# Issuing the two row scores of a pair behind one wait

## The edit

The wait on `rowscore_used`, the count of finished row maxima, is made once for a pair, ahead of its first row score, and it asks for both of the maxima before it. `i` is the tile of the group, and `i % 2` its bank.

```diff
                 for i in tiles:
                     if i == 0:
                         pe.wait_ge(operands_in[g], 16 * DMAS_IN * (p + 1 + gg // NG))
-                    wait(pe, rowscore_used, (NG * p + gg) * HG * T + i - 1)
+                    if i % 2 == 0:
+                        wait(pe, rowscore_used, (NG * p + gg) * HG * T + i)
                     h, qt, e = 2 * g + i // GS, i % GS // 2, i % 2
                     rows = side(e, ROWS)
                     pe.matmul(rowscore[:, e, :], q_op[batch][rows, FORM_A, h, P * qt:P * qt + P],
```

## The program it belongs to

```python
def attention(x):                            # 16 heads of 8 features, b 8, s 512, d 128
    q, k, v = x @ W_q, x @ W_k, x @ W_v
    latent_kv = (k + v) @ W_down_kv
    k_rec, v_rec = heads(latent_kv @ W_up_k), heads(latent_kv @ W_up_v)
    scores = einsum('bhqd,bhkd->bhqk', heads(q), k_rec) / sqrt(d)
    scores = scores * exp(-0.01 * abs(t[:, None] - t[None, :]))
    return merge(softmax(scores) @ v_rec) @ W_o

x = x + layernorm(attention(layernorm(x)))
x = x + layernorm(ffn(layernorm(x)))         # (silu(x @ gate) * (x @ up)) @ down, hidden 384
```

## Where the time went without the edit

| | before |
|---|---|
| time, median of 3 runs | 695.35 us (682.25 to 699.98) |
| the profiled execution | 682.67 us, span 680.9 us |
| TensorE matmul busy | 547.9 us (80%) |
| VectorE busy | 522.6 us (77%) |
| ScalarE busy | 359.3 us (53%) |
| GpSimd busy | 336.5 us (49%) |
| row scores, line 447, 512 matmuls | 157.8 us busy, 414 ns mean of one |
| row maxima, line 715, 512 | 336.1 us busy, 685 ns mean of one |
| chain that ended last, by engine | PE 47%, DVE 24%, issue 10%, POOL 7% |

### Its profile

How to read it: one execution, slowest core, us unless ns; L and a number is a source line. 1 busy time by engine, 2 the same in 40 slices (tenths; PEclk the granted TensorE clock), 3 DMA queues, 4 the chain that set the end, 5 groups by cost and what they waited for, 6 DMA issues and landing times.

```text
span 680.9 us, 13451 instructions
## 1 busy us (share of the span) xinstructions
PE 547.9 (80%) x4048; PEld 231.8 (34%) x4048; DVE 522.6 (77%) x1751; ACT 359.3 (53%) x444; POOL 336.5 (49%) x356
## 2 busy tenths in 40 slices
PE   3246888789898879987996979987998899889825
PEld 1121332343243324432343424442344234333322
DVE  1438888997699859987796859997698889997334
ACT  2321365665555646554654646564655475647611
POOL 6020237046936496366926397357924541464241
PEclk9995698997899979998897989999898899989958
DMA  3685425360425333350426324360425220000000
GB/s 80 200 185 186 111 50 177 92 132 8 141 96 127 64 99 122 96 111 2 141 97 126 65 49 141 103 133 3 141 97 121 53 49 3 24 13 2 16 16 16
DMA packets 55502, 59.39 MB, mean 87 GB/s; under 512 B 7753, under 2 KB 42697, under 8 KB 55433
## 3 DMA queue, kind: packets, MB, share of 16 engines
q1 hardware_dynamic: 54872, 56.69, 32.0%
q0 software_dynamic: 560, 1.84, 0.9%
HBM read 30.26 MB, written 27.26 MB: 84 GB/s over the span
## 4 chain that ended last, share of the span: by engine, by line
PE 47%; DVE 24%; issue 10%; POOL 7%; ACT 4%; SPq 3%; DMA 2%; DVEq 1%; POOLq 0%; ACTq 0%
PE o_acc L457 12%; DVE max_junk L715 12%; PE rowscore L447 10%; PE work L519 5%; PE work L482 3%; PE work L523 3%; DVE stats L677 3%; PE score L413 3%; PE work L498 2%; POOL x_res L839 2%; SPq L305 2%; DVE score L705 2%; PE score L433 2%; POOL forms L283 2%; ACT probs L592 2%
## 5 line engine op out<-in xcount | busy, mean ns | idle before, releaser
L715 DVE CUSTOM_DVE_ANT_0 max_junk<-rowscore,fix_row 128x512 bf16<-128x512 f32 x512 | 336.1, 685 | 59.7 <-PE rowscore L447 56.1
L592 ACT ACTIVATE probs<-score 128x1024 f32<-128x1024 f32 x256 | 262.1, 1024 | 216.0 <-PE score L433 215.1
L447 PE MATMUL rowscore<-k_op,q_op 48*128 48x512 bf16 x512 | 157.8, 414 | 44.2 <-DVE row_max L715 41.1
L457 PE MATMUL o_acc<-probs,v_op 128*32 128x512 f32 x960 | 137.0, 645 | 0.0
L705 DVE TENSOR_TENSOR score<-score,fix_key 128x256 f32<-128x256 f32 x256 | 109.3, 427 | 19.8 <-PE score L422 19.6
L833 POOL TENSOR_TENSOR rstd<-rstd,minus_half 128x4 f32<-128x4 f32 x32 | 33.1, 1034 | 169.5 <-DVE rstd L698 169.4
L447 PEld LDWEIGHTS rowscore<-k_op,q_op 48*128 48x128 bf16 x512 | 39.1, 94 | 209.4 <-DVE row_max L715 145.3
L413 PE MATMUL score<-q_op,k_op 51*128 51x256 bf16 (+2 forms) x384 | 65.0, 290 | 23.1 <-DMA q_op<-neg_max 18.8
L859 POOL CAST neg_max<-max_rest 16x128 bf16<-16x128 f32 x32 | 9.0, 281 | 130.5 <-DVE max_rest L738 130.5
L422 PE MATMUL score<-q_op,k_op 48*128 48x128 bf16 x512 | 72.9, 226 | 0.0
L433 PE MATMUL score<-q_op,shift_rows 51*128 51x128 bf16 x512 | 66.3, 227 | 7.5 <-DVE score L705 7.5
(11 more groups left out here) (117 smaller groups left out, 650.7 us busy)
## 6 DMA issues: line engine op xcount, KB each, us to landing
qk_rows<-parts SPq DMA_DIRECT2D x32, 384.0 KB, 3.2
q_op<-qk_rows SPq DMA_DIRECT2D x64, 192.0 KB, 3.7
k_op<-qk_rows SPq DMA_DIRECT2D x64, 192.0 KB, 4.7
qk_rows<-parts SPq DMA_DIRECT2D x32, 256.0 KB, 3.2
qk_rows<-parts SPq DMA_DIRECT2D x32, 128.0 KB, 3.0
q_op<-neg_max SPq DMA_DIRECT2D x192, 4.0 KB
x_in<-L_attn_x SPq DMA_DIRECT2D x8, 256.0 KB, 2.7
x_res<-L_attn_x SPq DMA_DIRECT2D x8, 256.0 KB, 4.7
```

The costliest lines, as they stand in the source:

```text
L447: pe.matmul(rowscore[:, e, :], q_op[batch][rows, FORM_A, h, P * qt:P * qt + P], k_op[batch][rows, KEY_A, h, :], start=True, stop=True).the ...
L457: mm = pe.matmul(o_acc[32 * i:32 * i + 32, :], v_op[par][:, kt, g * HG + i, :], probs[:, (n + i // 2) % 4, i % 2, :], start=kt == 0, stop= ...
L592: nc.scalar.activation(probs[:, n % 4], score[:, n % 2], ACT.Exp, scale=SCORE_SCALE).then_inc(exp_done, 1)
L715: nc.vector.tensor_tensor_reduce(out=max_junk[:, e, :], in0=rowscore[:, e, :], in1=fix_row[:, first:first + S], scale=1.0, scalar=-3.0e38, ...
```

## Measured

Change in run time: +4.0%.

The changed kernel takes 713.0 us (median of 4 runs, 709.23 to 717.7), against 692.24 us for the kernel before (median of 4 runs beside it, 682.25 to 699.98). The ratio is 1.040, 95% interval 1.026 to 1.054: slower. The ratio leaves out runs of the kernel before that lay over 1.5% above its fastest, so it compares a mean of 713.2 us with one of 685.7 us, which is why it is larger than the 20.8 us between the medians.

A forecast was written before the change was run, and what follows sets the result against it. TensorE and VectorE pace each other in attention, with VectorE the one waited for in most slots. 125 pairs at 0.37 us give 46 us, less a quarter 35, less 10 us 25: 720 us, between 702 and 742.

The forecast's parts named there:

- the end of the pair of row scores: TensorE, attention stage: two row scores issued together run side by side, both done in 0.39 us, so the end doesn't move.
- 0.37 us in a slot: VectorE, from fix to next maximum: 0.71 us in place of 0.34 where the row scores stood apart, 0.37 us more.
- About half of the 256 pairs: Row scores on TensorE: 157.8 us busy, between 212 all apart and 106 all paired, so 125 pairs stood apart; 46 us.
- A quarter of the slots: Slots where VectorE reads a job between fix and maximum: a quarter off the 46 us, which leaves 35.
- 10 us more: Slots where other waits (exponentials, the DMA of the maxima) absorb the delay: 10 us off the 35, which gives 25.
- The way to no slowdown: TensorE's long jobs hide the delay in the next slot's wait for TensorE: 693 us; chance of within 2%, 0.22.

## Review

### Why the prediction was right, and what it left out

The main cause: the first row score of a slot now starts only when the second maximum before it is done, and VectorE, which before had to wait for a row score in only 66 of 256 slots, sits idle behind its fix until that row score arrives. It waits in 61 more slots, 21.8 us more in total; with the overlap that it lost (5.6 us of busy time) that is 27.4 us, and the profiled span grew by 26.6. Delaying only VectorE's first maximum until both row scores are in, with TensorE's code as before, made the kernel 4.3% slower (interval 2.9 to 5.8%), as much as the change did (4.0%, interval 2.6 to 5.4%); at the same granted clock, 0.903, the two kernels took 712.59 and 713.15 us.

Point by point:

- For TensorE the end of the pair of row scores was to stay where it was. It held. Both row scores run side by side in 0.39 us behind the later maximum, where the second used to run alone. TensorE's matmul busy time fell by 39.2 us while the kernel grew slower: what ran in parallel now had run before while TensorE waited for VectorE.
- VectorE was to lose 0.37 us in a slot where the two row scores had stood apart. Measured in such a slot: from the fix to the next maximum 0.72 us in place of 0.34, so 0.38 us.
- About half of the 256 pairs were taken to stand apart, from the busy time of the row scores, 157.8 us, set against 106 us for all in pairs. That held in its scale: the changed kernel, where all are in pairs, has 106.7 us. Counted in the trace of the kernel before, 151 pairs start over 0.1 us apart, 94 of them by more than the length of a row score.
- A quarter of the slots was taken off for jobs that VectorE reads between the fix and the maximum. It was right: the maximum comes right behind the fix in 188 of 256 slots, and behind something else in 27%. Then 10 us more were taken off for other waits, with no row behind that size. Together this left 25 us, or 68 slots at 0.37 us; the waits rose by 61, and from fix to maximum the 188 slots lost 24 us. Without the 10 us the sum would have been 35 us, so that it came this close is in part luck. What absorbs the delay in the other slots wasn't tested one by one. When VectorE got 0.27 us of other work in front of the maximum, the change cost 6 us in place of 21, which shows that work there does cover the wait.
- The way to no slowdown was that TensorE's long jobs absorb the delay. It doesn't hold for this kernel, but it is real: with maxima of half the columns, where VectorE waits for a row score 138 times even without the change, the change cost 5.4 us, 0.8%.
- The term that was missing from the sum is TensorE's clock. The kernel before took 680.45 and 684.9 us in runs with a mean granted clock of 0.921, and 690.03 us at 0.911; the changed kernel 709.23 us at 0.912 and 717.7 us at 0.887. At nearly the same clock (0.911 and 0.912) the change costs 19.2 us, 2.8%; two runs of the kernel before on a second chip, 692.41 us at 0.910 and 694.83 us at 0.905, put it at 16.8 us against the 709.23 and at 18.3 us against the 713.15 that the changed kernel took at 0.903. The rest of the 4.0% goes with the clock, as far as these few runs tell: no run of the changed kernel had more than 0.912, where the kernel before reached 0.921. Such a mean mixes stretches at two levels: in the changed kernel the granted clock is 0.50 from 51 to 84 us and 1.00 from 85 to 136 us. The Trainium skill, "TensorE: Matmul & The Clock Gate", section "Part 1: The HAM clock gate (the "warmup" mystery)", says that the gate has two levels, 1.2 and 2.4 GHz, and goes by how busy the engine has lately been. The trace agrees on the two levels. Whether the changed kernel gets a lower clock because TensorE waits more, or had worse draws in four runs, isn't settled: the kernel with only VectorE delayed also had 0.892 to 0.903 in three of its four runs, with TensorE's matmul busy time higher than before (567.5 us against 547.9).

The forecast of 720 us stands 7 us above the 713.0 measured; of these, 3 us are the base, which was 695.35 us when it was made and 692.24 us beside the changed kernel.

### What to carry to other kernels

With two buffers between a producer and a consumer, what each buffer's own release gives is the head start of the first item; joining the two releases saved the producer nothing here, where the second already waited for the same event, and it exposed the producer's latency (here 0.14 us until the matmul starts, 0.39 us of matmul, and 0.18 us until VectorE has it) at the consumer. To price it, compare that latency with what the consumer has to do between the two buffers (here the fix, 0.34 us), and count only the slots that the consumer paces. A drop in the producer's busy time (here 51 us of row scores) says nothing of the gain if that work ran while the producer was waiting.

### What the runs showed of the hardware

- The kernel before took 680.45 and 684.9 us at a mean granted clock of TensorE of 0.921, and 690.03 us at 0.911: 5 to 10 us for 0.01. On a second chip it took 684.67 us at 0.922 and 694.83 us at 0.905, 10.2 us for 0.017. The changed kernel, whose TensorE waits more for VectorE, varied by 8.5 us (709.23 to 717.7) for 0.025. That fits a kernel that reacts more to the clock the nearer TensorE is to setting the pace, but it rests on few runs.
- A VectorE instruction of 0.43 us is followed by the next after 0.34 us when that one is ready, and the overlap is lost when it has to wait. A memset of 0.27 us ahead of 256 maxima, 69.6 us busy in all, cost the kernel before some 40 us, part of it with a lower granted clock (0.862 to 0.889).
